# Routed expert stage: expert weights as the stationary operand of the up projections, copied per tile by ScalarE, and unread products ahead of the stage

**Profiler page.** One profiled execution on the slowest core, in us unless ns is written; L12 is line 12 of the kernel. 1 busy time (PEld: TensorE's weight loads), 2 busy tenths in 40 slices (PEclk: granted clock), 3 DMA queues, 4 the chain that ended last, 5 costly groups with the idle time before them and its releaser, 6 DMA issues. The chain is left out here.

```text
span 1100.4 us, 16307 instructions
## 1 busy us (share of the span) xinstructions
PE 975.6 (89%) x5468; PEld 754.7 (69%) x5469; DVE 638.9 (58%) x1312; ACT 407.7 (37%) x654; POOL 275.4 (25%) x260
## 2 busy tenths in 40 slices
PE   4899999969999999778788799889994999999994
PEld 2678878858888887456676679677872566666663
DVE  5667849951222223768897899666776433333331
ACT  2644522121111111686775777364541121222120
POOL 3000000133454433350034011200001244444442
PEclk9999999989999999888997999989996899999998
DMA  5600040015667654002000010062116122322331
GB/s 140 209 2 21 20 136 20 20 58 160 184 189 202 168 147 96 0 1 76 1 1 1 1 39 2 4 242 93 40 58 198 35 40 47 48 43 43 48 43 20
DMA packets 67811, 79.62 MB, mean 72 GB/s; under 512 B 12656, under 2 KB 52171, under 8 KB 67755
## 3 DMA queue, kind: packets, MB, share of 16 engines
q1 hardware_dynamic: 54123, 60.27, 16.8%
q0 software_dynamic: 13632, 18.62, 9.9%
HBM read 60.73 MB, written 17.83 MB: 71 GB/s over the span
## 5 line engine op out<-in xcount | busy, mean ns | idle before, releaser
L2910 PE MATMUL ps<-w_L_ffn_w,room 128*128 x312 | 148.9, 601 | 0.6 <-DVE room L3071 0.6
L269 POOL TENSOR_TENSOR norm_vec<-norm_vec,powers 128x4 f32<-128x4 f32 (+3 forms) x27 | 28.8, 1067 | 370.1 <-DVE norm_vec L263 369.2
L2628 DVE TENSOR_TENSOR room<-room,ps 128x1024 f32<-128x1024 f32 x24 | 29.3, 1220 | 111.0 <-issue 75.9
L2874 POOL DMA_INDIRECT out_x<-f_yo,f_give x39 | 62.0, 1589 | 122.7 <-DVE f_yo L3088 119.7
L2976 ACT ACTIVATE room<-ps 128x512 f32<-128x512 f32 x39 | 23.3, 598 | 181.3 <-PE ps L2910 181.3
L2910 PEld LDWEIGHTS ps<-w_L_ffn_w,room 128*128 128x128 f32 x312 | 56.9, 193 | 42.1 <-issue 40.1
L2278 PE MATMUL ps<-b_room,room 128*128 128x256 f32 x384 | 85.0, 379 | 0.0
L2278 PEld LDWEIGHTS ps<-b_room,room 128*128 128x128 f32 x384 | 72.9, 190 | 9.9
L2238 POOL DMA_INDIRECT acc_rows<-f_eo,f_idx x32 | 52.4, 1637 | 100.4 <-DVE f_eo L2657 52.6
L430 PE MATMUL ps<-a_vblk,a_pT 128*128 128x51 f32 (+1 forms) x640 | 75.1, 273 | 0.0
L2925 PE MATMUL ps<-w_L_ffn_w,room 128*128 x312 | 73.9, 380 | 0.9 <-DVE room L3076 0.9
(11 more groups left out here) (383 smaller groups left out, 2074.2 us busy)
## 6 DMA issues: line engine op xcount, KB each, us to landing
w_L_ffn_w<-in_L_ffn_w SPq DMA_DIRECT2D x24, 512.0 KB, 8.9
b_room<-in_L_ffn_Wg SPq DMA_DIRECT2D x16, 512.0 KB
b_room<-in_L_ffn_Wu SPq DMA_DIRECT2D x16, 512.0 KB
b_room<-in_L_ffn_Wd SPq DMA_DIRECT2D x16, 512.0 KB, 6.5
xn_rows<-xn_sb SPq DMA_DIRECT2D x8, 512.0 KB, 2.9
x_sb<-in_x SPq DMA_DIRECT2D x4, 512.0 KB, 6.4
xn_sb<-in_L_ffn_w SPq DMA_DIRECT2D x2, 1024.0 KB, 8.0
x_sb<-acc_rows SPq DMA_DIRECT2D x4, 512.0 KB, 5.4
```

Source lines behind the costliest of these rows:

```text
L269: pool.tensor_tensor(nv[:, 7, lo:hi], nv[:, 6, lo:hi], self.K.npow[:, lo:hi], ALU.pow).then_inc(self.s_pow, 1)
L2628: dve.tensor_tensor(hT[p][:, :, :].rearrange("p a c -> p (a c)"), ge[p][:, :], ps[:, 2:4, :].rearrange("p a c -> p (a c)"), ALU.mult).then ...
L2874: pool.indirect_dma_start(out_rows[:, :], bass.IndirectOffsetOnAxis(ap=give[:, j:j + 1], axis=0), yo[j % 2][:, :], None, compute_op=ALU.ad ...
L2910: m = pe.matmul(ps[:, banks[p], :], xsT[p][:, i * P:(i + 1) * P], w[:, e, i, :], start=(i == 0), stop=(i == KT - 1))
```

**Starting point.**

- median of 3 runs: 1101.86 us (1098.8 to 1103.93)
- profiled execution: its time, its span: 1102.23 us, 1100.4 us
- PE busy: 975.6 us, 89% of the span
- PEld busy: 754.7 us, 69%
- DVE busy: 638.9 us, 58%
- ACT busy: 407.7 us, 37%
- POOL busy: 275.4 us, 25%
- mean granted TensorE clock: 0.949

**Reference program.**

```python
def _L3_ffn_ref(hidden_states, wg, w1, w3, w2):   # E = 8, H = 256, I = 512
    x = hidden_states.reshape(-1, H)
    probs = jax.nn.softmax(x @ wg.T, axis=-1)
    topk_w, topk_idx = jax.lax.top_k(probs, 2)
    topk_w = topk_w / jnp.sum(topk_w, axis=-1, keepdims=True)
    expert_w = jnp.sum(jax.nn.one_hot(topk_idx, E) * topk_w[..., None], axis=1)
    h1 = jnp.einsum('th,eih->tei', x, w1)
    h3 = jnp.einsum('th,eih->tei', x, w3)
    y = jnp.einsum('tei,ehi->teh', jax.nn.silu(h1) * h3, w2)
    return jnp.einsum('te,teh->th', expert_w, y).reshape(orig_shape)
...
x = x + jnp.tanh(g_ffn[3]) * _L3_ffn_ref(_layernorm(x, axis=-1), ...)
```

**Modification.** The two up projections swap their operands: the expert's weights are stationary, in 128 x 128 pieces, and the turned rows (128 columns) move, so the product comes out turned (hidden units on the partitions). The four transposes of the hidden tile, their PSUM banks and VectorE's copy of them are gone, and the down projection reads `hid` as it is. The weights of a tile's expert are copied by ScalarE into a buffer `wb` (two of them, in the room of `xn`, whose rows have left for DRAM by then): each tile has two copies of 128 x 1024, made two tiles ahead. In the head, TensorE makes float32 products of 512 columns that nobody reads: two before the ranking, five between it and the slot products, three behind them. The order of the first tile changes: its first up projection stands before the second gathered tile is turned, and the products for the slots' weights stand inside tile 1.

```diff
@@ -2828,15 +2828,17 @@
         cmp = sbuf(nc, r, tag + "cmp", [1, NTILE, E])
         cnt = sbuf(nc, r, tag + "cnt", [1, NTILE])
         room = K.room[:, :, :].rearrange("p a c -> p (a c)")
-        s1, hid, hT = ([room[:, (2 * n + i) * F:(2 * n + i + 1) * F] for i in range(2)] for n in range(3))
+        s1, hid = ([room[:, (2 * n + i) * F:(2 * n + i + 1) * F] for i in range(2)] for n in range(2))
         xs, xsT = ([room[:, 6 * F + (2 * n + i) * D:6 * F + (2 * n + i + 1) * D] for i in range(2)] for n in range(2))
         yo = [sbuf(nc, r, tag + f"yo{i}", [P, D]) for i in range(2)]
+        wb = [K.xn[:, 8 * i:8 * i + 8, :].rearrange("p t d -> p (t d)").rearrange("p (n k f) -> p n k f", n=2, k=KT)
+              for i in range(2)]
         (step, far, ratio, oh_rdy, rank_ps, cells, slot_ps, take_rdy, give_rdy, w_rdy, w_ps, te_rdy, xt_ps, xt_sb, h1_ps,
-         up_ps, silu, h_sb, ht_ps, ht_sb, y_ps, y_sb, w2_in, yo_free) = semaphores(
+         up_ps, silu, h_sb, w_sb, y_ps, y_sb, w2_in, yo_free) = semaphores(
             nc, r, tag, "step far ratio oh_rdy rank_ps cells slot_ps take_rdy give_rdy w_rdy w_ps te_rdy xt_ps xt_sb "
-            "h1_ps up_ps silu h_sb ht_ps ht_sb y_ps y_sb w2_in yo_free")
+            "h1_ps up_ps silu h_sb w_sb y_ps y_sb w2_in yo_free")
         x_in, y_out = K.rows_taken, K.rows_given
-        UP1, UP3, HT, Y_BANK, X_BANK = (0, 1), (2, 3), (4, 5), 6, 7
+        UP1, UP3, Y_BANK, X_BANK = (0, 1), (2, 3), 6, 7
         TOTAL, RANK, SLOT, WEIGHT = 4, 5, 6, 5
         assert NTILE % 2
 
@@ -2878,8 +2880,14 @@
 
             @block.tensor
             def _(pe):
-                for sem in (ht_ps, y_ps):
-                    pe.sem_inc(sem, 2)
+                def keep_busy(n):
+
+                    for _ in range(n):
+                        pe.matmul(ps[:, UP1[0], :], K.ident[:, :], K.x[:, 0:2, :].rearrange("p t d -> p (t d)"),
+                                  start=True, stop=True)
+
+                pe.sem_inc(y_ps, 2)
+                keep_busy(2)
                 pe.wait_ge(oh_rdy, 1)
                 flat = both[:, :, :].rearrange("p t e -> p (t e)")
                 for n in range(NT):
@@ -2889,12 +2897,15 @@
                     m = pe.matmul(ps[:, RANK, n * E:NT * E], ahead.onesb[:, :], flat[:, 0:(NT - n) * E], start=False,
                                   stop=(n == NT - 1), skip_group_check=True)
                 m.then_inc(rank_ps, 1)
+                keep_busy(5)
                 for n in range(TOP):
                     for t in range(NT):
                         pe.wait_ge(cells, n + 1)
                         m = pe.matmul(ps[:, SLOT, 0:NTILE], in_lane[:, n, :, t], in_tile[:, n, t, :],
                                       start=(n == 0 and t == 0), stop=(n == TOP - 1 and t == NT - 1))
                 m.then_inc(slot_ps, 1)
+                keep_busy(3)
+
                 def turn(p, there):
                     pe.wait_ge(x_in[p], there)
                     for n in range(KT):
@@ -2905,80 +2916,105 @@
                     where = te[0:1, j:j + 1] if isinstance(j, int) else te[0:1, bass.ds(j, 1)]
                     return pe.value_load(where, min_val=0, max_val=E - 1)
 
-                def up(j, p, e, w, banks, done):
-                    for i in range(KT):
-                        m = pe.matmul(ps[:, banks[p], :], xsT[p][:, i * P:(i + 1) * P], w[:, e, i, :],
-                                      start=(i == 0), stop=(i == KT - 1))
+                def up(j, p, n, banks, done):
+                    pe.wait_ge(w_sb, 2 * j + n + 1)
+                    for f in range(FT):
+                        for i in range(KT):
+                            m = pe.matmul(ps[:, banks[p], f * P:(f + 1) * P], wb[p][:, n, i, f * P:(f + 1) * P],
+                                          xsT[p][:, i * P:(i + 1) * P], start=(i == 0), stop=(i == KT - 1))
                     m.then_inc(done, 1)
 
-                def turn_hidden(j, p):
+                def down(j, p, e):
                     pe.wait_ge(h_sb, j + 3)
-                    pe.wait_ge(ht_sb, j + 1)
-                    for f in range(FT):
-                        m = pe.transpose(ps[:, HT[p], f * P:(f + 1) * P], hid[p][:, f * P:(f + 1) * P], K.ident[:, :])
-                    m.then_inc(ht_ps, 1)
-
-                def down(j, p, e):
-                    pe.wait_ge(ht_sb, j + 3)
                     pe.wait_ge(y_sb, j + 2)
                     for f in range(FT):
-                        m = pe.matmul(ps[:, Y_BANK, 0:D], hT[p][:, f * P:(f + 1) * P], w2[:, e, f, :],
+                        m = pe.matmul(ps[:, Y_BANK, 0:D], hid[p][:, f * P:(f + 1) * P], w2[:, e, f, :],
                                       start=(f == 0), stop=(f == FT - 1))
                     m.then_inc(y_ps, 1)
 
-                def tile(j, p, before, there):
-
-                    e = expert_of(j)
+                def slot_weights():
+                    pe.wait_ge(w_rdy, 1)
+                    for n in range(TOP):
+                        for t in range(NT):
+                            m = pe.matmul(ps[:, WEIGHT, 0:3 * NTILE], in_lane[:, n, :, t],
+                                          in_w[:, n, t, :, :].rearrange("p a j -> p (a j)"),
+                                          start=(n == 0 and t == 0), stop=(n == TOP - 1 and t == NT - 1))
+                    m.then_inc(w_ps, 1)
+
+                def tile(j, p, before, there, between=None):
+
                     pe.wait_ge(xt_sb, j + 1)
                     pe.wait_ge(silu, j + 1)
-                    up(j, p, e, w1, UP1, h1_ps)
-                    if before is not None:
-                        turn_hidden(j - 1, 1 - p)
+                    up(j, p, 0, UP1, h1_ps)
+                    if between is not None:
+                        between()
                     pe.wait_ge(h_sb, j + 1)
-                    up(j, p, e, w3, UP3, up_ps)
+                    up(j, p, 1, UP3, up_ps)
                     if there is not None:
                         pe.wait_ge(xt_sb, j + 2)
                         turn(p, there)
-                    if before is not None:
-                        down(j - 1, 1 - p, before(j - 1))
-                    return e
+                    if before:
+                        down(j - 1, 1 - p, expert_of(j - 1))
 
                 turn(0, 16)
+                pe.wait_ge(te_rdy, 1)
                 pe.wait_ge(xt_sb, 1)
+                pe.wait_ge(silu, 1)
+                up(0, 0, 0, UP1, h1_ps)
                 turn(1, 16)
-                pe.wait_ge(te_rdy, 1)
-                pe.wait_ge(K.experts_in, 16 * n_up)
-                tile(0, 0, None, 32)
-                pe.wait_ge(w_rdy, 1)
-                for n in range(TOP):
-                    for t in range(NT):
-                        m = pe.matmul(ps[:, WEIGHT, 0:3 * NTILE], in_lane[:, n, :, t],
-                                      in_w[:, n, t, :, :].rearrange("p a j -> p (a j)"),
-                                      start=(n == 0 and t == 0), stop=(n == TOP - 1 and t == NT - 1))
-                m.then_inc(w_ps, 1)
+                pe.wait_ge(h_sb, 1)
+                up(0, 0, 1, UP3, up_ps)
+                pe.wait_ge(xt_sb, 2)
+                turn(0, 32)
                 pe.wait_ge(w2_in, 16 * len(w2_loads))
-                with pe.Fori(0, (NTILE - 3) // 2) as k:
-                    e = tile(2 * k + 1, 1, expert_of, 16 * k + 32)
-                    tile(2 * k + 2, 0, lambda j: e, 16 * k + 48)
-                tile(NTILE - 2, 1, expert_of, None)
-                last = tile(NTILE - 1, 0, expert_of, None)
-                turn_hidden(NTILE - 1, 0)
-                down(NTILE - 1, 0, last)
+                tile(1, 1, True, 32, slot_weights)
+                tile(2, 0, True, 48)
+                with pe.Fori(1, (NTILE - 3) // 2) as k:
+                    tile(2 * k + 1, 1, True, 16 * k + 32)
+                    tile(2 * k + 2, 0, True, 16 * k + 48)
+                tile(NTILE - 2, 1, True, None)
+                tile(NTILE - 1, 0, True, None)
+                down(NTILE - 1, 0, expert_of(NTILE - 1))
 
             @block.scalar
             def _(act):
                 act.wait_ge(far, 1)
                 act.activation(vec[:, 3, :], vec[:, 2, :], ACT.Exp).then_inc(ratio, 1)
 
+                def expert_of(j):
+                    where = te[0:1, j:j + 1] if isinstance(j, int) else te[0:1, bass.ds(j, 1)]
+                    return act.value_load(where, min_val=0, max_val=E - 1)
+
+                def copy_weights(p, n, e):
+                    w = (w1, w3)[n]
+                    act.activation(wb[p][:, n, :, :], w[:, e, :, :], ACT.Copy).then_inc(w_sb, 1)
+
                 def gated(j, p):
                     act.wait_ge(h1_ps, j + 1)
                     act.wait_ge(h_sb, j + 1)
                     act.activation(s1[p][:, :], ps[:, UP1[p], :], ACT.Silu).then_inc(silu, 1)
 
+                def tile(j, p):
+
+                    gated(j, p)
+                    e = expert_of(j + 2)
```

(30 more changed lines are left out.)

**After the run.** Faster: a run takes 1.3% less time than it did.

The changed kernel takes 1087.05 us (median of 4 runs, 1083.68 to 1089.12) against 1101.12 us before; the ratio is 0.9872, with a 95% interval from 0.9849 to 0.9894. It is faster by 1.3%, or 14 us. The prediction was 1086 us in a range of 1077 to 1097.

What follows compares the result with a forecast made beforehand. The prediction took TensorE to set the pace of the routed stage. Savings of 11.5 us in the tiles, 4 us in the head and 1.3 us at the end, about 17 us, led to 1086 us, range 1077 to 1097.

Steps and rivals of the forecast that it cites:

- A tile's gain: Routed stage: each tile loses 0.3 us of its 5.82 us, over 39 tiles 11.5 us.
- 0.117 us a record: Up projections: price of a weight load, from the attention's 51-column products; 32 records cost 3.75 instead of 3.44 us.
- streaming alone: Up projections: a record would need 0.107 us, and the tile would lose the full 0.43 us of transposes.
- The strongest rival: Up projections: loads hide only in part, 0.18 us a record, tile 1.9 us more, kernel near 1172 us; slower overall 0.09.
- ScalarE's copies: Tiles: two copies of about 1.03 us, 2.7 us with the activation, under a tile's 5.4 us: no cost.
- The head: Before the tiles: unread products keep the clock up and products for the slots' weights move into tile 1: 4 us saved.
- That step: Head: the slot products' 2.32 us counted as low-clock time that unread products would help, within the 4 us.
- Moving the products for the slots' weights into tile 1: Head: counted as part of the 4 us saving, with no size of its own.
- The five unread products: Head, before the slot products: may take up to a microsecond back if they run at the low clock.
- The end: After the last tile: the chain of transposes and a VectorE copy (0.7 us) goes, saving 1.3 us.
- The sum: Whole kernel: 11.5 us from tiles, 4 us before them and 1.3 us after them, about 17 us saved.

**Why the prediction was right, and where its sum was not.**

**The main cause.** The kernel is 14 us faster because TensorE, which bounds the routed stage with no gap between its products, has less to do in each of 39 tiles: 5.52 instead of 5.82 us. The four transposes of the hidden tile left (0.43 us), and the up products became slower by 0.13 us. With only the transposes and VectorE's copy of their result taken out, and the operands as they were, the tile took 5.38 us and the kernel 0.9871 of its time (0.9835 to 0.9906), the same as the full change with 0.9872 (0.9849 to 0.9894). In the traces the way from tile 1 to the last scatter became 16.6 us shorter by the missing transposes alone, and 11.5 us by the full change. The gain therefore comes from the missing transposes, and swapping the operands is the price paid for it: 0.14 us a tile, 5.1 us in all, which the gain in the head pays back in part.

**A tile's gain was forecast as 0.3 us, and was 0.30 us; its price was mis-sized and then guessed back.** The prediction took 0.117 us a record from the attention's 51-column products and came to 3.75 us for the 32 records, which leaves 0.12 us of gain; against 0.43 us with streaming alone, it settled between the two without a reason, so that the 0.3 came out is in part luck. The records take 3.57 us, 0.112 us each. The term that was mis-sized is the 0.117 us: it was busy time over count, and busy time holds the whole length of the last record of every run of products; the distance between two starts does not. The attention's products in the kernel before are 2.33 us busy for 20 records, but the next product starts 2.17 us after the first, so they take 0.109 us each. The changed kernel's up records show the same: 146.2 us over 1248 is 0.117 us too, while their starts lie 0.112 us apart. The mechanism that it stood for was right: with 64 instead of 128 moving columns the 32 records still took 3.52 us, so at 128 columns a record is bound by its weight load (0.110 us), which is barely longer than the streaming (0.107 us). A fixed price of each record is ruled out by float32 products of 32 rows in the attention, 0.053 us a record. By the Trainium skill, page "TensorE: Matmul & The Clock Gate", section "LDWEIGHTS (loading the stationary operand)", a load takes, in ns, the number of its columns over 1.2, which by estimate is 107 ns for 128. The 110 ns measured here agree within 4%. The strongest rival, load and streaming added up to 0.18 us a record and a kernel of 1172 us, did not come: 32 records would have taken 5.8 us.

**ScalarE's copies were forecast as free, and are.** They take 1.06 us each, 82 us in all, made two tiles ahead. Cut to 16 columns, they left the tile at 5.51 us.

**The head was forecast at 4 us and gave 2.6 us.** The prediction wanted the unread products to hold the clock up for tile 0 and for the slot products (32 narrow float16 products, whose result GpSimd needs for the first gather), and counted the slot products' 2.32 us among what the low clock costs. That step failed: their time does not hang on the clock. They took 2.32 us at the granted clock of 0.50 before and after the change, and 2.31 us at 1.00 in an execution of the same head. In the changed kernel's own trace the clock was not held up for them either: the five unread products between the ranking and them ran at 1.00, then TensorE had 2.37 us without work while VectorE made the slot tables, and the slot products ran at 0.50. In two other executions of this head the clock fell only during the slot products (0.84 on average) or just behind them. Moving the products for the slots' weights into tile 1 saved nothing, since TensorE is the limit there too (2.07 us before, 2.00 after). The five unread products, which the prediction feared would take up to a microsecond back, took nothing: they ran at the full clock, and the slot products waited for VectorE after them.

What does work is the full clock for tile 0's up projections. The three unread products behind the slot products fill the wait for the gather (granted 0.55), and the clock is full when the first tile comes. Put alone into the kernel before, they shortened tile 0's up records from 5.84 to 3.70 us and the way from the first gather to tile 1 from 11.69 to 9.51 us. They hold that tile's rows up by some 0.7 us (3.58 us from the gather's issue to the turn, 2.92 before). In the changed kernel that way took 9.99 us with no unread products, 8.73 us with the last three, and 9.14, 8.64 and 8.08 us in three executions of the head with all ten. So the unread products are worth 0.9 to 1.9 us in it; with the clock full in both orders, the new order and shape of tile 0 are worth another 0.4 to 1.4 us (9.51 us against 8.08 to 9.14). One and the same head differs by about 1 us between executions, also in the old order (11.69 and 12.62 us), so the parts are known no better than that, and whether the first seven unread products bring anything stays open.

**The end was forecast at 1.3 us and gave nothing.** The prediction shortened TensorE's chain there, and it did get shorter: the last down projection starts 2.66 us after the next-to-last instead of 3.19. But the last scatter does not wait for it. GpSimd waits for the landing of the scatter before, 4.48 us after its issue in the kernel before and 4.46 us in the changed one, and the last result lay ready over 2 us ahead of that in both.

**The sum.** Tiles, head and end gave 11.5 + 2.6 + 0 = 14.1 us in the traces, against 11.5 + 4 + 1.3, about 17 us, forecast; the medians differ by 14.07 us. That the two agree so closely is chance: the four runs of the changed kernel spread over 5.4 us.

**What to carry to other kernels.**

When an operand swap saves a transpose, price both sides by the distance between starts: the transposes that go, and the new records at the longer of weight load and streaming. At 128 moving float32 columns the two are nearly equal, so cutting a 512-column product into 128-column ones cost 4%, and 64 columns saved only 1% of the records' time. Unread products paid where they ran directly up to the work that they were to warm the clock for; with 2.4 us without work behind them, the clock lasted in some executions and not in others. Before paying for the clock, find out whether the work is slower without it: the slot products were not slower. And take a head's time from more than one execution: the same one differed by 1 us here. At the end of a stage look for what the last transfer waits for before counting a saving on the computing engine.

**What the runs showed of the hardware.**

- A weight load of a full 128 x 128 float32 stationary operand and the streaming of the record before it overlap almost fully: 0.112 us a record with 128 moving columns, 0.110 us with 64 and 0.109 us with 51.
- ScalarE's reading and writing 2 x 128 x 1024 float32 in SBUF per tile did not slow TensorE's loads or streaming: 5.52 us a tile with full copies and 5.51 us with 16-column ones.
- The slot products (32 records of 39 float16 columns) took 2.31 to 2.33 us in all eight traces, at a granted clock of 0.50 in six of them, 0.84 in one and 1.00 in one. What sets their pace of 0.072 us a record stays open. The 32 weight products, with 117 columns, took 2.15 to 2.18 us at the full clock.
- The granted clock of one and the same head takes another course from execution to execution: with all ten unread products, the slot products ran at 0.50, 0.84 and 1.00.
